# Causal attention between two FP4 feed-forwards: two masks on another engine, new orders, no loop

### Which function is being tuned?

```python
# x: (8, 1024, 256) float32, 16 heads of 16, hidden size 704, FP4 blocks of 16
x = x + 0.5 * ffn(layernorm(x), w_gate, w_up, w_down)   # every operand of its products is FP4-quantized
x = x + attn(layernorm(x), Wq, Wk, Wv, Wo)
x = x + 0.5 * ffn(layernorm(x), w_gate, w_up, w_down)
# attn:
logits = einsum('bhqd,bhkd->bhqk', q, k) * 16 ** -0.5
logits = where(causal_mask, -finfo.max, logits)         # key after query
attn = exp(logits - max(logits, -1)); attn = attn / attn.sum(-1)
out = einsum('bhqk,bhkd->bhqd', attn, v) @ Wo.T
```

### What does the change do?

The two-head units on the diagonal (t of 0, 1, 4, 5) get their mask no longer by an extra matmul per PSUM bank from `ident_bf` and `mask_last`, but on VectorE: the plain maximum over both heads becomes, for each head, the fused add of the mask and maximum that one-head units already have. The two bf16 constants go. The order of the units, `LATE`, and the order lists of all three engines are new. The loop over batches 1 to 6 becomes Python's, so all 32 groups are written out with constant wait values.

```diff
@@ -1073,24 +1069,24 @@
             widths = [CHUNK - max(0, t - 4 * j) * P for j, t in STEPS]
 
 
-            UNIT_ORDER = ((5, 0, 0), (5, 0, 1), (7, 0, 1), (7, 1, 1), (6, 1, 1), (3, 0, 0), (4, 0, 0), (6, 1, 0),
-                          (6, 0, 0), (4, 1, 0), (7, 0, 0), (6, 0, 1), (5, 1, 0), (1, 0, 0), (7, 1, 0), (3, 0, 1),
-                          (4, 0, 1), (2, 0, 1), (0, 0, 0), (2, 0, 0))
+            UNIT_ORDER = ((5, 1, 0), (5, 0, 0), (7, 0, 1), (2, 0, 0), (3, 0, 1), (7, 1, 1), (3, 0, 0), (7, 0, 0),
+                          (1, 0, 0), (5, 0, 1), (2, 0, 1), (0, 0, 0), (4, 1, 0), (7, 1, 0), (4, 0, 0), (6, 1, 0),
+                          (4, 0, 1), (6, 1, 1), (6, 0, 1), (6, 0, 0))
             UNITS = []
             for t, c, p in UNIT_ORDER:
                 w = min(CHUNK, (t + 1) * P - c * CHUNK)
                 UNITS.append((p, 2 if 2 * w <= CHUNK else 1, t, c, w))
             NU = len(UNITS)
-            LATE = 9
-
-            PE_ORDER = ("unit scores unit values scores unit out1 scores scores unit values scores unit scores "
-                        "values unit scores values scores scores unit scores unit values unit scores scores unit "
-                        "values max scores unit scores values unit scores unit scores values scores unit scores "
-                        "values unit scores unit scores values scores unit scores out0 unit values unit scores "
-                        "scores unit values").split()
-            ACT_ORDER = ("exp copy1 exp sums1 exp exp exp exp exp exp exp exp copy0 exp exp max_hi exp exp exp "
-                         "exp exp exp exp exp exp sums0 exp exp exp").split()
-            DVE_ORDER = ("unit unit unit rl unit unit unit unit unit unit max unit max_lo unit unit unit unit "
+            LATE = 10
+
+            PE_ORDER = ("unit scores unit scores values unit scores unit scores values unit scores unit scores "
+                        "values unit scores scores values unit scores scores unit values out1 unit scores scores "
+                        "unit values max scores unit scores values unit scores unit scores values scores unit "
+                        "scores unit values scores unit scores values unit scores scores unit values out0 scores "
+                        "unit scores values").split()
+            ACT_ORDER = ("exp exp copy1 exp exp exp exp exp exp exp exp sums1 copy0 exp exp max_hi exp exp exp "
+                         "exp exp exp exp exp exp exp exp exp sums0").split()
+            DVE_ORDER = ("unit unit unit unit unit unit unit unit unit unit max unit max_lo unit rl unit unit "
                          "unit unit unit unit unit unit").split()
 
 
@@ -1142,13 +1138,9 @@
 
                 def groups(eng, group):
 
-                    for g in range(GROUPS):
-                        group(0, g, False)
-                    with eng.Fori(1, BATCH - 1) as b:
+                    for b in range(BATCH):
                         for g in range(GROUPS):
-                            group(b, g, False)
-                    for g in range(GROUPS):
-                        group(BATCH - 1, g, True)
+                            group(b, g, b == BATCH - 1)
 
                 LAST = (BATCH - 1, GROUPS - 1)
 
@@ -1246,22 +1238,15 @@
 
                             qs, ks, _ = ring[g % RING]
                             p, per, t, c, w = UNITS[u]
-                            masked = c == t // 4 and per == 2
                             for n in range(per):
                                 for e in range(2):
                                     if n == 0:
                                         free(e)
                                     rows = slice(e * HALF, e * HALF + STACK)
                                     mm = T.matmul(ps[e][:, n * w:(n + 1) * w], qs[rows, p + n, t * P:(t + 1) * P],
-                                                  ks[rows, p + n, c * CHUNK:c * CHUNK + w], start=n == 0, stop=True,
-                                                  skip_group_check=True)
-                                    if n == per - 1 and not masked:
+                                                  ks[rows, p + n, c * CHUNK:c * CHUNK + w], start=True, stop=True)
+                                    if n == per - 1:
                                         mm.then_inc(s["smax"], 1)
-                            if masked:
-                                for e in range(2):
-                                    T.matmul(ps[e][:, 0:2 * w].rearrange("p (h w) -> p h w", h=2)[:, :, w - P:w], ident_bf[:],
-                                             mask_last[:].unsqueeze(1).broadcast_to([P, 2, P]), start=False, stop=True,
-                                             skip_group_check=True).then_inc(s["smax"], 1)
 
                         def turn_max(b, g, ps):
                             once(pe, "mx", b * GROUPS + g, 1)
@@ -1475,16 +1460,16 @@
                             if u == 0:
                                 once(dve, "mx", n, 0)
                             once(dve, "smax", n * (2 * NU), u + 1)
-                            if c == t // 4 and per == 1:
+                            if c == t // 4:
 
                                 dve.nop(nofuse=True)
-                                last = V.tensor_tensor_reduce(
-                                    out=ps[:, 0:w], in0=ps[:, 0:w], in1=mask_qk[:, CHUNK - w:CHUNK], scale=1.0,
-                                    scalar=MASKED, op0=ALU.add, op1=ALU.max, accum_out=part_max[:, half, p, t, c:c + 1])
+                                for h in range(per):
+                                    last = V.tensor_tensor_reduce(
+                                        out=ps[:, h * w:(h + 1) * w], in0=ps[:, h * w:(h + 1) * w],
+                                        in1=mask_qk[:, CHUNK - w:CHUNK], scale=1.0, scalar=MASKED, op0=ALU.add,
+                                        op1=ALU.max, accum_out=part_max[:, half, p + h, t, c:c + 1])
                             else:
-                                last = V.tensor_reduce(part_max[:, half, p:p + per, t, c],
-                                                       ps[:, 0:per * w].rearrange("p (h w) -> p h w", h=per),
-                                                       AX.X, ALU.max)
+                                last = V.tensor_reduce(part_max[:, half, p, t, c:c + 1], ps[:, 0:w], AX.X, ALU.max)
                             last.then_inc(s["reduced"], 1)
 
                         def finish_max(b, g):
```

More of the change, by code:

```diff
@@ L103, in build @@
         pick = sb(top, "pick", [P, 3 * HALF], BF16)
-        ident_bf = sb(top, "ident_bf", [P, P], BF16)
-        mask_last = sb(top, "mask_last", [P, P], BF16)
         mask_qk = sb(top, "mask_qk", [P, CHUNK], F32)
@@ L302, in _ @@
                         V.tensor_copy(mask_kq[rows, HALF:2 * HALF], full_mask[rows, rows])
-                    V.tensor_copy(ident_bf[:], ident[:])
-                    V.tensor_copy(mask_last[:], mask_qk[:, CHUNK - P:CHUNK])
                 @block.tensor
```

### What does the profiler show before the change?

The page is one execution under the profiler, slowest core; times in us unless marked ns, Lnnn a source line. Parts: engine busy times, 40 slices in busy tenths (PEclk is TensorE's granted clock), DMA queues, the critical chain, the costliest instruction groups (busy, mean ns, idle before and its releaser), DMA issues. The chain is left out here.

```text
span 2360.2 us, 52679 instructions
## 1 busy us (share of the span) xinstructions
PE 2167.8 (92%) x15752; PEld 1485.5 (63%) x15752; DVE 1849.0 (78%) x3951; ACT 1281.5 (54%) x2765; POOL 861.5 (37%) x1386
## 2 busy tenths in 40 slices
PE   4899999979999999899898989989998979999998
PEld 3788888868864444444444444444443968888887
DVE  7899999977776777677677767767760679999996
ACT  3445545424424766666566666666674245555553
POOL 4788888841120000000000000000000078888885
PEclk6899999989986999999899999999996989999998
DMA  6000000007983554345345434543401300000000
GB/s 198 1 0 0 0 0 0 0 1 260 311 232 50 73 75 71 57 63 76 50 65 76 67 54 70 76 58 61 71 13 38 115 6 18 22 18 18 22 18 23
DMA packets 113771, 143.20 MB, mean 61 GB/s; under 512 B 43169, under 2 KB 80417, under 8 KB 113441
## 3 DMA queue, kind: packets, MB, share of 16 engines
q1 hardware_dynamic: 113568, 140.68, 28.5%
HBM read 80.35 MB, written 60.29 MB: 60 GB/s over the span
## 5 line engine op out<-in xcount | busy, mean ns | idle before, releaser
L1388 ACT ACTIVATE probs<-av_ps 128x512 f32<-128x512 f32 (+3 forms) x1024 | 476.2, 494 | 192.9 <-PE hT_ps L1290 70.8
L1485 DVE TENSOR_REDUCE part_max<-gu_ps 128x1 f32<-128x512 f32 (+2 forms) x579 | 360.3, 655 | 111.9 <-PE gu_ps L1255 102.2
L1281 PE MATMUL av_ps<-q_stack,k_stack 50*128 50x512 f32 (+3 forms) x1024 | 380.2, 422 | 66.4 <-ACT probs L1388 59.6
L1452 POOL TENSOR_TENSOR ao<-sums,rl 128x512 f32<-128x512 f32 x32 | 33.9, 1059 | 1094.1 <-DVE rl L1508 1094.1
L1281 PEld LDWEIGHTS av_ps<-q_stack,k_stack 50*128 50x128 f32 x1024 | 177.7, 191 | 282.9 <-ACT probs L1388 264.9
L1307 PE MATMUL hT_ps<-probs,v_group 128*17 128x512 f32 (+3 forms) x3072 | 338.1, 514 | 0.0
L1255 PE MATMUL gu_ps<-k_stack,q_stack 48*128 48x512 f32 (+3 forms) x1122 | 320.5, 432 | 17.3 <-issue 12.2
L1388 ACT ACTIVATE probs<-hT_ps 128x512 f32<-128x512 f32 (+3 forms) x512 | 248.0, 484 | 149.4 <-PE av_ps L1290 116.6
L1481 DVE CUSTOM_DVE_ANT_0 gu_ps<-gu_ps,mask_qk 128x384 f32<-128x384 f32 (+1 forms) x382 | 232.1, 634 | 110.8 <-PE gu_ps L1255 71.4
L736 PE MATMUL gu_ps<-wguT_hi,ffn_xT_hi 128*128 128x512 f32 (+1 forms) x768 | 312.3, 407 | 6.8 <-DVE ffn_xT_lo L612 4.7
L736 PE MATMUL gu_ps<-wguT_hi,ffn_xT_lo 128*128 128x512 f32 (+1 forms) x768 | 290.5, 378 | 0.0
(11 more groups left out here) (215 smaller groups left out, 5062.7 us busy)
## 6 DMA issues: line engine op xcount, KB each, us to landing
q_stack<-q_parts SPq DMA_DIRECT2D x192, 128.0 KB, 5.6
k_stack<-k_parts SPq DMA_DIRECT2D x192, 128.0 KB, 6.7
q_parts<-qkv_parts SPq DMA_DIRECT2D x32, 512.0 KB, 2.9
k_parts<-qkv_parts SPq DMA_DIRECT2D x32, 512.0 KB, 3.0
v_ones<-qkv_vst SPq DMA_DIRECT2D x16, 544.0 KB, 3.0
v_group<-v_ones SPq DMA_DIRECT2D x32, 272.0 KB, 8.9
xs<-in_L_attn_x SPq DMA_DIRECT2D x8, 1024.0 KB, 12.0
attn_rows<-ao SPq DMA_DIRECT2D x32, 256.0 KB, 2.6
```

The source lines that it names most:

```text
L1281: mm = T.matmul(out[e][:, 0:widths[i]], ks[rows, pair, t * P:(t + 1) * P], qs[rows, pair, (j + 1) * CHUNK - widths[i]:(j + 1) * CHUNK], st ...
L1388: S.activation(probs[:, i % 2, 2 * pair + e, 0:widths[i]], scores[x % SCORES][:, 0:widths[i]], ACT.Exp, scale=DH ** -0.5).then_inc(s["prob ...
L1452: G.tensor_tensor(ao[:, :, :].rearrange("p t (h d) -> p (t h) d", h=GROUP), sums[:, :, :, 0:DH].rearrange("p t h d -> p (t h) d"), rl[:, : ...
L1485: last = V.tensor_reduce(part_max[:, half, p:p + per, t, c], ps[:, 0:per * w].rearrange("p (h w) -> p h w", h=per), AX.X, ALU.max)
```

### What were the times without the change?

| | before |
|---|---|
| time, median of 3 runs | 2368.48 us (2361.97 to 2430.98) |
| the profiled execution, its own time | 2361.97 us |
| its span | 2360.2 us |
| TensorE busy | 2167.8 us, 92% |
| VectorE busy | 1849.0 us, 78% |
| ScalarE busy | 1281.5 us, 54% |
| GpSimd busy | 861.5 us, 37% |
| granted TensorE clock, mean | 0.947 |

### What was predicted before the run?

The prediction took TensorE to set the pace in the attention, busy 92% of the span. From 2362 us it took off 43 us for the loop and 20 us for the masks, giving 2299 us, range 2268 to 2330 us.

### Faster or slower?

New time over old: 1.0336, so slower.

| | before | after |
|---|---|---|
| time, median of 12 runs each | 2377.44 us | 2459.05 us |
| span of the profiled execution | 2360.2 us | 2446.2 us |
| TensorE busy | 2167.8 us | 2265.4 us |
| VectorE busy | 1849.0 us | 1889.6 us |
| ScalarE busy | 1281.5 us | 1276.4 us |

The change makes the kernel slower: ratio 1.0336, 95% interval 1.0278 to 1.0394. The ratio leaves out runs more than 1.5% above the fastest of their kernel; the medians are of all runs. The forecast was 2299 us. TensorE is busy 97.6 us longer although it has 256 matmuls less (15,496 against 15,752).

The account below looks back on a forecast made before the run.

Parts of the forecast that it names:

- the loop costs 43 us: Attention loop: 24 groups average 34.2 us against 32.4 us written out, so writing all out saves 24 x 1.8 = 43 us.
- TensorE gains 0.6 us a group from the masks: Eight mask matmuls per group leave TensorE: bound 2.1 us, estimate 0.6 us on the path, 20 us over 32 groups.
- VectorE's extra masking mostly hides: VectorE's 16 masked maxima for 8 plain ones: 6.1 us against 4.4 us a group, mostly hidden in 8 idle us.
- the new order is worth nothing by itself: New unit order: counted as no gain by itself; it must absorb VectorE's longer hold of the banks.
- The strongest way to the other side: VectorE's extra work falls in PSUM bank waits, accumulator reads add as much: 3.4 us a group, 109 us, ending at 2388 us.

### Why was the prediction wrong?

The main cause is TensorE's clock. Taking the mask matmuls of the two-head units off TensorE makes the granted clock fall from 2.4 to 1.2 GHz, most often just behind those units: its mean between 800 and 1700 us is 0.83, against 0.98 before. A group takes 31.9 us at full clock and 37.0 on average. Putting the eight matmuls per group back while VectorE goes on masking too took the time from 2459 to 2361 us.

- **That the loop costs 43 us** was right in its size. With only the loop written out the kernel took 2321.9 us, ratio 0.978, its span was 37.5 us shorter, and all of its groups between 800 and 1700 us ran in 32.3 us at full clock. The prediction put this price down to the jump and the register waits, and part of it was the clock: in the kernel before it fell after each pause at a jump back, for 4 to 14 us, and a group behind a jump took 37.0 us as the group with the jump did (37.2).
- **That TensorE gains 0.6 us a group from the masks** was right only at full clock: in the old order a group went from 32.3 to 31.7 us. The step that failed is that this counts on the path by duration alone. With the old order, written out, moving the masks to VectorE took the median from 2321.9 to 2394.5 us and the fastest run from 2315.0 to 2350.0; between 800 and 1700 us the mean clock went from 1.00 to 0.95 in the profiled execution. In the new order it took the median from 2364.6 to 2459.1 us. The matmuls that seemed a cost kept the clock up. The prediction named a full-clock price for every term and no price for the clock, although the profile before showed falls after pauses of the loop.
- **That VectorE's extra masking mostly hides** was right. The new masked maxima took 455 and 326 ns (448 and 317 forecast), and with the matmuls in place a group took 32.8 us whether VectorE masked them or not.
- **That the new order is worth nothing by itself** was wrong on the other side. With the masks on TensorE in both and no loop in either, the new order took the median from 2321.9 to 2364.6 us: 0.5 us a group at full clock, 16 us in all, and three falls of the clock between 800 and 1700 us where the old order had none. Where the 0.5 us goes was not isolated. One place to look is the turn of the maxima: in the changed kernel TensorE waits there 30 times, 39.7 us in all, for VectorE's last masked maximum.
- **The strongest way to the other side** was put down to VectorE and a wait for PSUM banks, with 2388 us. Its terms add up otherwise: 2362 + 109 - 43 - 20 = 2408 us. The direction came true and the mechanism did not: a kernel with VectorE's full new load and the matmuls kept took 2361 us.

The parts do not multiply up. By medians, 0.978 for the loop, 2394.5 / 2321.9 = 1.031 for the masks and 2364.6 / 2321.9 = 1.018 for the order give 1.027; measured was 1.034. By the fastest runs they give 1.011 against 1.035. So in the new order the missing matmuls cost more than in the old one: 1.040 against 1.031 by medians, 1.035 against 1.015 by the fastest runs.

That the place of the matmuls counts and not TensorE's total work is shown by a pair. Eight matmuls of the same shape hung on wide units elsewhere left the stretch before a fall at 3.38 busy of 4 us, and the kernel took 2581 us. Four mask matmuls on the two narrow units alone brought it to 2370 us, and the falls 17 to 21 us after GpSimd's division, 15 of the changed kernel's 21, were gone. That the small busy share is what brings a fall is not shown: stretches of 3.1 to 3.4 of 4 us pass at full clock in most groups. The Trainium skill says on the page TensorE: Matmul & The Clock Gate, in "Part 1: The HAM clock gate", that the throttled state is the default and activity releases it. The runs agree for the narrow units, where extra matmuls raised the clock between 800 and 1700 us from 0.83 to 0.92 or 0.96; on the wide units they did not (0.74). The same page, in "A second HAM failure mode: psum-queue depth-cycling", tells of a kernel in which TensorE idles for very short times between groups of matmuls, often enough that the clock swings between its two levels. The trace fits it, with 0.44 us as the longest gap in the 4 us before the fall at 951 us, but does not show that the gaps are the cause.

What stays open: what it is in these stretches that brings the fall, and why it comes in some groups and not in others with the same instructions (31.9 to 42.8 us a group). Also open is what brings the falls 25 to 31 us after a division, which stay in the new order with all mask matmuls in place (three to four between 800 and 1700 us). Also that no arrangement with VectorE's masks was found that keeps the clock; none was looked for.

### What carries over to other kernels?

Before taking a matmul away from a TensorE that is busy nine tenths of the time, time that removal alone and read the granted clock beside the busy time in short stretches of the place that it leaves, not the mean of the stage: a fall cost about 7 us here (132 us over 19 falls), many times the 0.6 us saved. The kernel before did not show the danger, since its clock was 1.00 at these places except behind the jumps of its loop. A row "busy" does not show a fall either, since matmuls at 1.2 GHz are busy too; besides the clock, the matmuls begun over whole groups do (6531 in 900 us against 7227, with some 216 mask matmuls). And time the parts of a joint change apart: writing out the loop alone was 2.2% faster (1.1 to 3.2%).

### What did the runs show of the hardware that was not expected?

- In the changed kernel the granted clock fell from 2.4 to 1.2 GHz with TensorE busy for 3.3 to 3.8 of the 4 us before, by the profile, and stayed down for 3.4 to 38 us, while TensorE was busy for 3.6 to 4.0 of every 4 us. Other stretches, as thin as 3.1 of 4 us, passed at 2.4 GHz.
- Eight bf16 matmuls of 128x256 per group, 0.9 us at full clock (32.8 against 31.9 us), made the changed kernel 4% faster at one place of the group (2361 against 2459 us) and 5% slower at another (2581 us); between the fastest runs it is 3.6% and 3.9%.
- The same code spreads with its clock from run to run: the changed kernel's twelve runs reach from 2431 us at a mean clock of 0.900 to 2532 us at 0.842.
